# Queries and keys projected in transposed form, rotary in half-dimension banks, halves joined by SBUF transfers, norms by a product with ones

**Profile.** One profiled execution on the slowest core, in us unless ns is written; L12 is line 12 of the kernel. 1 busy time (PEld: TensorE's weight loads), 2 busy tenths in 40 slices (PEclk: granted clock), 3 DMA queues, 4 the chain that ended last, 5 costly groups with the idle time before them and its releaser, 6 DMA issues.

```text
span 1018.6 us, 28005 instructions; the slowest of 8 cores (1015.4 to 1018.6 us)
## 1 busy us (share of the span) xinstructions
PE 919.3 (90%) x8608; PEld 504.5 (50%) x8768; DVE 597.8 (59%) x1327; ACT 648.2 (64%) x713; POOL 506.6 (50%) x883
## 2 busy tenths in 40 slices
PE   1699999999999999999999999999999999999882
PEld 1245545454555555555554444555555555555441
DVE  4479876665565545554578877666656554444322
ACT  2034456665678878988933354675686788889850
POOL 8467755644544534444447766555554443333212
PEclk9999999999999999999999999999999999999986
DMA  9911110110110100110011111111111000000000
GB/s 195 154 26 43 63 42 26 41 63 24 39 45 22 44 22 32 34 43 22 23 43 42 43 43 43 43 43 43 43 43 43 23 22 23 22 22 3 22 21 21
DMA packets 14731, 42.22 MB, mean 41 GB/s; under 512 B 1472, under 2 KB 4704, under 8 KB 14592
## 3 DMA queue, kind: packets, MB, share of 16 engines
q1 hardware_dynamic: 9744, 34.22, 9.6%
q0 software_dynamic: 4848, 6.21, 4.4%
HBM read 29.85 MB, written 16.78 MB: 46 GB/s over the span
## 4 chain that ended last, share of the span: by engine, by line
PE 72%; DVE 8%; issue 8%; ACT 5%; POOL 3%; DMA 3%; DVEq 1%; POOLq 0%; ACTq 0%; SPq 0%
PE s_ps L657 19%; PE dn_ps L568 11%; PE dn_ps L675 11%; PE dn_ps L593 9%; PE dn_ps L636 9%; ACT e_s L896 5%; DMA wqkv_s<-wqkv 2%; PE dn_ps L577 2%; PE dn_ps L565 2%; PE dn_ps L621 1%; PE dn_ps L590 1%; PE dn_ps L633 1%; PE dn_ps L602 1%; DVE x1f L830 1%; DVE st L838 1%
## 5 line engine op out<-in xcount | busy, mean ns | idle before, releaser
L896 ACT ACTIVATE e_s<-s_ps,cbias 128x1024 bf16<-128x1024 f32 (+1 forms) x576 | 593.4, 1064 | 258.8 <-PE s_ps L657 239.6
L657 PE MATMUL s_ps<-qt_s,kt_s 128*128 128x512 bf16 x1026 | 310.9, 378 | 21.1 <-ACT e_s L896 10.3
L675 PEld LDWEIGHTS dn_ps<-v_s,e_s 128*128 128x128 bf16 x4268 | 183.7, 97 | 113.6 <-issue 36.2
L568 PE MATMUL dn_ps<-wqkv_s,xt_s 128*128 128x512 bf16 x657 | 204.6, 388 | 12.7 <-DMA wqkv_s<-wqkv 11.5
L675 PE MATMUL dn_ps<-v_s,e_s 128*128 128x65 bf16 x4268 | 204.2, 193 | 8.1 <-POOL e_s L966 2.6
L966 POOL TENSOR_SCALAR_AFFINE_SELECT e_s<-e_s 128x512 bf16<-128x512 bf16 x128 | 82.3, 643 | 127.1 <-ACT e_s L896 126.5
L657 PEld LDWEIGHTS s_ps<-qt_s,kt_s 128*128 128x128 bf16 x1088 | 86.4, 97 | 102.3 <-issue 64.1
L593 PE MATMUL dn_ps<-wffn_s,x1t 128*128 128x512 bf16 x482 | 129.9, 383 | 1.0 <-issue 0.3
L636 PE MATMUL dn_ps<-wo_s,ctxt 128*128 128x512 bf16 x467 | 120.9, 385 | 2.4 <-DVE ctxt L807 1.5
L959 POOL TENSOR_TENSOR rot<-pa,pb 128x256 bf16<-128x256 f32 (+1 forms) x96 | 70.5, 735 | 79.0 <-DVE pb L743 78.9
L568 PEld LDWEIGHTS dn_ps<-wqkv_s,xt_s 128*128 128x128 bf16 x696 | 65.3, 99 | 52.1 <-issue 6.0
(11 more groups left out here) (129 smaller groups left out, 979.6 us busy)
## 6 DMA issues: line engine op xcount, KB each, us to landing
xf<-x SPq DMA_DIRECT2D x32, 512.0 KB, 3.6
y<-x1f SPq DMA_DIRECT2D x32, 512.0 KB, 2.6
wqkv_s<-wqkv POOLq DMA_DIRECT2D x6, 512.0 KB, 25.7
wo_s<-wo POOLq DMA_DIRECT2D x2, 1024.0 KB, 37.6
bqkvb<-bqkv POOLq DMA_DIRECT2D x1, 384.0 KB, 9.9
cos_s<-costab SPq DMA_DIRECT2D x1, 256.0 KB, 6.6
sin_s<-sintab SPq DMA_DIRECT2D x1, 256.0 KB, 10.4
bob<-bo POOLq DMA_DIRECT2D x1, 256.0 KB, 28.9
```

The source lines that it names most:

```text
L568: mm = t.matmul(o, xt[g % 2][:, c * 128:(c + 1) * 128], wqkv[:, c * 1536 + nb * 512:c * 1536 + (nb + 1) * 512], start=False, stop=(c == 7))
L657: mm = t.matmul(ps[:, o + 512 * n:o + 512 * n + 512], ktv[:, j, kv_slot(g, blk)], qt[g % QT_BUFS][:, 4 * H * 128:(4 * H + 4) * 128], start ...
L675: mm = t.matmul(ps[:, o + h * 65:o + (h + 1) * 65], esb[:, es + (4 * n + h) * 128:es + (4 * n + h + 1) * 128], vsb[:, at:at + 65], start=( ...
L896: a.activation(out=esb[:, es:es + w], in_=ps[:, o:o + w], func=AF.Exp, scale=0.125, bias=cbias[g % 2][:, 0:1]).then_inc(a_e, 1)
```

**Timings so far.**

| what | value |
|---|---|
| median of 3 runs | 1020.93 us (1020.92 to 1105.53) |
| profiled execution, its own time | 1020.21 us |
| its span, slowest core | 1018.6 us |
| spans of the 8 cores | 1015.4 to 1018.6 us |
| PE busy | 919.3 us, 90% |
| ACT busy | 648.2 us, 64% |
| DVE busy | 597.8 us, 59% |
| POOL busy | 506.6 us, 50% |
| chain that ended last | PE 72%, DVE 8%, issue 8%, ACT 5%, POOL 3%, DMA 3% |

**Task.**

```python
# x: (16, 2048, 1024) float32; 16 query heads, 4 key/value heads, head size 64
def rotary(x, freqs):
    x1, x2 = x[..., ::2], x[..., 1::2]
    cos, sin = jnp.cos(freqs), jnp.sin(freqs)
    return jnp.concatenate([x1 * cos - x2 * sin, x1 * sin - x2 * cos], axis=-1)

h = layernorm(x)
q, k, v = h @ Wq + bq, h @ Wk + bk, h @ Wv + bv     # split in heads
q, k = rotary(q, freqs), rotary(k, freqs)
scores = q @ k.T / 8, causal mask, softmax over keys
x = x + layernorm((softmax @ v) @ Wo + bo)
h = layernorm(x)                                    # W_real, W_imag: 512 x 512, unfolded from G1, G2
x = x + layernorm(concat(h_r @ W_real.T - h_i @ W_imag.T + b_r, h_r @ W_imag.T + h_i @ W_real.T + b_i))
```

**Patch.** Q and k are projected with the weight as the stationary operand and the tokens moving, so that head dimensions stand on partitions: 64 products of 128 columns for q in two banks, 16 for k, and for v nine of 256 columns in the third bank. The host reorders the weight columns so that the even members of the rotary pairs of eight heads lie in one 128-row group and the odd ones in another. DVE adds the bias from PSUM into SBUF, then multiplies by cosines and by sines; POOL subtracts. The transposes of `rot`, their DVE copies and the product that spreads the bound are gone; twelve transfers from SBUF to SBUF for each tile bring the two halves of each head together in `qt` and `kt`. The rotary tables are loaded anew for each tile. The squared norms come from ten products of 128 columns with a matrix of ones; the bound is then on all partitions, and POOL scales it. The planner's entries and its constants follow.

```diff
-SINGLE_UNTIL = 5
+SINGLE_UNTIL = 4
+TAB_BUFS = 3
...
-    kn = dict(c=0.0, s=1.0, a=1.2, e=1.8, f=2.6, sboost=0.0)
+    kn = dict(c=-0.2, s=1.0, a=1.24, e=1.74, f=2.67, sboost=0.0)
...
                 elif name == "qkv":
                     nb, m = ev[2:]
-                    o = f32_of(ev[:3])
                     if m == 0:
                         if nb == 0:
                             t.wait_ge(v_xt, g + 1)
-                            if g == 0:
-                                t.wait_ge(s_bq, 16)
                         if g == 0:
                             t.wait_ge(s_wq[nb], 16 * 2)
                         wait_bank(ev[:3])
-                        t.matmul(o, r128[:], bqkvb[:, nb * 512:(nb + 1) * 512], start=True, stop=False)
+                    cols = wqkv_cols(nb, m)
+                    if nb < 2 or m < 2:
+                        for c in range(8):
+                            mm = t.matmul(f32_of(ev[:3], m * 128, (m + 1) * 128),
+                                          wqkv[:, c * 1536 + cols:c * 1536 + cols + 128],
+                                          xt[g % 2][:, c * 128:(c + 1) * 128],
+                                          start=(m == 0 and c == 0), stop=(nb < 2 and m == 3 and c == 7))
                     else:
-                        c = m - 1
-                        mm = t.matmul(o, xt[g % 2][:, c * 128:(c + 1) * 128],
-                                      wqkv[:, c * 1536 + nb * 512:c * 1536 + (nb + 1) * 512],
-                                      start=False, stop=(c == 7))
-                        if c == 7:
-                            mm.then_inc(p_qkv, 1)
+                        ov = f32_of(ev[:3], 256, 512)
+                        if m == 2:
+                            if g == 0:
+                                t.wait_ge(s_bq, 16)
+                            t.matmul(ov, r128[:], bvb[:], start=False, stop=False)
+                        for c in range(4 * (m - 2), 4 * (m - 1)):
+                            mm = t.matmul(ov, xt[g % 2][:, c * 128:(c + 1) * 128],
+                                          wqkv[:, c * 1536 + 1280:c * 1536 + 1536], start=False, stop=(c == 7))
+                    if m == 3:
+                        mm.then_inc(p_qkv, 1)
...
-                elif name == "qt":
-                    t.wait_ge(g_rot, 3 * g + 2)
+                elif name == "nrm":
+                    t.wait_ge(a_sq, 2 * (g + 1))
                     wait_bank(ev)
                     for c in range(8):
-                        mm = t.transpose(bf16_of(ev, c * 128, (c + 1) * 128), rot[g % 2][:, c * 128:(c + 1) * 128], eyeb[:])
-                    mm.then_inc(p_qt, 1)
-                elif name == "kt":
-                    t.wait_ge(g_rot, 3 * (g + 1))
-                    t.wait_ge(a_sq, 2 * (g + 1))
-                    if g == 0:
-                        t.wait_ge(s_eye, 16)
-                    wait_bank(ev)
-                    for c in range(2):
-                        t.transpose(bf16_of(ev, c * 128, (c + 1) * 128),
-                                    rot[g % 2][:, 1024 + c * 128:1024 + (c + 1) * 128], eyeb[:])
-                    ps, at = home(ev)
-                    for c in range(2):
-                        mm = t.transpose(ps[0:1, at + 256 + c * 128:at + 256 + (c + 1) * 128], qkp[g % 2][:, c:c + 1], eyef[:])
-                    mm.then_inc(p_kt, 1)
+                        t.matmul(f32_of(ev, 0, 128), ones[:], sqs[:, c * 128:(c + 1) * 128], start=(c == 0), stop=False)
+                    for c in range(8, 10):
+                        mm = t.matmul(f32_of(ev, 128, 256), ones[:], sqs[:, c * 128:(c + 1) * 128], start=False, stop=(c == 9))
+                    mm.then_inc(p_nrm, 1)
...
-                elif name == "bias":
-                    t.wait_ge(g_bound, g + 1)
-                    wait_bank(ev)
-                    t.matmul(f32_of(ev, 0, 1), eighth[:], bsq[:], start=True, stop=True).then_inc(p_bc, 1)
                 elif name == "s":
                     u = ev[1]
                     g, j, idx, blocks = UNITS[u]
                     ps, o = home(ev)
                     if idx == 0 and j == 0:
-                        t.wait_ge(v_qt, g + 1)
-                        t.wait_ge(v_kt, 2 * (g + 1))
-                        if g == 0:
-                            t.wait_ge(g_set, 2)
+                        t.wait_ge(s_qsh[g % 2], 64 * (g // 2 + 1))
+                        t.wait_ge(s_ksh[g % 2], 128 * (g // 2 + 1))
...
-                    w = 8 if nb < 2 else 4
+                    k = g % 2
                     ps, o = home(("qkv", g, nb))
                     v.wait_ge(p_qkv, q + 1)
-                    if q == 0:
-                        v.wait_ge(s_tab, 16 * 2)
-                    if q >= 3:
-                        v.wait_ge(g_rot, q - 2)
-                    src = bass.AP(ps, o, [[2048, 128], [64, w], [2, 32], [1, 2]])
-                    if nb == 2:
+                    if nb < 2:
+                        if q == 0:
+                            v.wait_ge(s_bqk, 16)
+                        if nb == 0:
+                            v.wait_ge(s_tab[g % TAB_BUFS], 16 * (g // TAB_BUFS + 1))
+                        if g >= 2:
+                            v.wait_ge(g_rq, g - 1)
+                        w, cosine, sine = 512, qc[k][nb], qs[k][nb]
+                        v.tensor_tensor(out=bass.AP(sine, 0, [[512, 128], [128, 4], [1, 128]]),
+                                        in0=bass.AP(ps, o, [[2048, 128], [128, 4], [1, 128]]),
+                                        in1=bass.AP(bqk, 4 * nb, [[10, 128], [1, 4], [0, 128]]), op=ALU.add).then_inc(v_add, 1)
+                    else:
                         if g >= KV_SLOTS:
                             v.wait_ge(p_av, UNITS_BEFORE[NT])
                         v.tensor_copy(out=bass.AP(vsb, kv_slot(g, i) * 260, [[KV_SLOTS * 260, 128], [65, 4], [1, 64]]),
                                       in_=bass.AP(ps, o + 256, [[2048, 128], [64, 4], [1, 64]])).then_inc(v_v, 1)
-                    v.tensor_tensor(out=bass.AP(pa[q % 3], 0, [[512, 128], [64, w], [2, 32], [1, 2]]), in0=src,
-                                    in1=bass.AP(cost, i * 32, [[512, 128], [0, w], [1, 32], [0, 2]]), op=ALU.mult)
-                    v.tensor_tensor(out=bass.AP(pb[q % 3], 0, [[512, 128], [64, w], [2, 32], [1, 2]]), in0=src,
-                                    in1=bass.AP(sint, i * 32, [[512, 128], [0, w], [1, 32], [0, 2]]),
+                        if g >= 2:
+                            v.wait_ge(g_rk, g - 1)
+                        w, cosine, sine = 256, kc[k], ks[k]
+                        v.tensor_tensor(out=bass.AP(sine, 0, [[256, 128], [128, 2], [1, 128]]),
+                                        in0=bass.AP(ps, o, [[2048, 128], [128, 2], [1, 128]]),
+                                        in1=bass.AP(bqk, 8, [[10, 128], [1, 2], [0, 128]]), op=ALU.add).then_inc(v_add, 1)
+                    v.wait_ge(v_add, q + 1)
+                    v.tensor_tensor(out=bass.AP(cosine, 0, [[w, 128], [128, w // 128], [1, 128]]),
+                                    in0=bass.AP(sine, 0, [[w, 128], [128, w // 128], [1, 128]]),
+                                    in1=bass.AP(tab[g % TAB_BUFS], 0, [[256, 128], [0, w // 128], [1, 128]]), op=ALU.mult)
+                    v.tensor_tensor(out=bass.AP(sine, 0, [[w, 128], [128, w // 128], [1, 128]]),
+                                    in0=bass.AP(sine, 0, [[w, 128], [128, w // 128], [1, 128]]),
+                                    in1=bass.AP(tab[g % TAB_BUFS], 128, [[256, 128], [0, w // 128], [1, 128]]),
                                     op=ALU.mult).then_inc(v_rot, 1)
...
-                elif name == "qtc":
-                    v.wait_ge(p_qt, g + 1)
-                    if g >= QT_BUFS:
-                        v.wait_ge(p_s, UNITS_BEFORE[g - QT_BUFS + 1])
-                    v.tensor_copy(out=qt[g % QT_BUFS][:], in_=bf16_of(("qt", g))).then_inc(v_qt, 1)
...
-                elif name == "ktc":
-                    v.wait_ge(p_kt, g + 1)
-                    if g >= KV_SLOTS:
-                        v.wait_ge(p_s, UNITS_BEFORE[NT])
-                    if g == 0:
-                        v.wait_ge(g_set, 2)
-                    ps = bf16_of(("kt", g), 0, 256)
-                    for b in range(2):
-                        v.tensor_copy(out=ktv[64 * b:64 * b + 64, b:4:2, kv_slot(g, i)],
-                                      in_=ps[64 * b:64 * b + 64, :].rearrange("p (c t) -> p c t", c=2)).then_inc(v_kt, 1)
                 elif name == "bmax":
-                    v.wait_ge(p_kt, g + 1)
+                    v.wait_ge(p_nrm, g + 1)
                     if g:
                         v.wait_ge(v_prod, g)
-                    ps, o = home(("kt", g))
-                    v.tensor_reduce(out=qkm[:], in_=bass.AP(ps, o + 256, [[2048, 1], [128, 2], [1, 128]]),
+                    ps, o = home(("nrm", g))
```

(104 more changed lines are left out.)

165 lines of the change are left out of this document (68 added, 97 removed).

**Estimate beforehand.** PE was taken to bound the kernel in nearly every stage. Saving 0.85 us a tile, 27 us over 32 tiles, with 2 us given back, made 1020.9 - 27 + 2 = 996 us, range 976 to 1018.

**Effect.** The kernel now needs 2.0% more time.

| kernel | median us | against the kernel before (95% interval) |
|---|---|---|
| before | 1020.92 | 1 |
| after | 1041.38 (1040.33 to 1041.70) | 1.0203 (1.0183 to 1.0223) |

The change makes the kernel 20.5 us slower; 996 us was forecast, with 976 to 1018 as the range. The profiled execution spans 1033.4 to 1040.0 us on the eight cores.

The account below looks back on a forecast made before the run.

Parts of the forecast that it names:

- The saving on PE: PE's projections, float32 transposes and one-column product: 0.85 us less a tile, 27 us over 32 tiles.
- I give 2 us back: DVE's lost q and k copies against its gained additions, plus transfers before the first score: 2 us added back.
- POOL subtracts as many elements as before: POOL's rotary subtraction: the same number of elements as before the change; no time was added for it.
- The way to the other side: Short tiles: DVE's longer chain arrives late, PE waits 3 us in 16 tiles, start 5 us longer; 1047 us, slower chance 0.15.
- a tile prepared ahead: Transfers between POOL's subtraction and the first score: a few microseconds, hidden except at the start.

**Why the prediction was wrong.**

**The saving on PE: right.** The step said that q and k projected with the weight stationary, products of 0.058 us for 128 columns, no float32 transposes and no one-column product take 27 us off PE. In the changed kernel 72 such products in a row took 4.18 us, which without the last one's own 0.22 us is 0.056 us each. With the multiplications reading PSUM and the additions taken out, PE of core 1 was busy for 903.8 us instead of 932.7, 28.9 us less, and with an order planned for that, 900.3, 32.4 us less; over the six cores whose products are all in the records the medians fell by 25.0 and 27.4 us, from 931.1 to 906.1 and 903.7. In the changed kernel itself only 16.8 us of it show. Part of the rest is the clock: between 50 and 950 us the kernel before had a granted clock of 1.00 on core 1, the changed one 0.98, and from 80 to 97 us, after a pause of PE, 0.50, the lower of the two levels. What stayed idle is the larger part of the miss: PE of core 1 idled 124.1 us instead of 84.6, so that what came off its work did not come off the time.

**"I give 2 us back" for DVE and the transfers: this step failed.** It saw that DVE was already at 41.56 of 50 us in the short tiles, set the copies that DVE loses against the additions it gains, and let that balance and the transfers together pass as 2 us. The balance was never summed. From the lines of operations of core 1: DVE loses 45.0 us (copies to `qt` and `kt` and of the bound), and gains 57.1 us of additions and 23.1 us on the multiplications (136.9 after, 113.8 before), 35.2 us more on balance. DVE's busy time, which counts the overlap of two instructions once, rises from 597.7 to 636.1 us, by 38.4 us, or 1.2 us a tile, and what was added lies between the projection and the score.

**The main cause** is that rotary work on DVE: an addition more for each bank, and multiplications with both operands in SBUF, which DVE and POOL pay for together. With the same instructions in the same order, and only the operand of the multiplications moved from SBUF back to PSUM, the kernel took 1029.8 us instead of 1041.4; without the additions as well it took 1013.2 us. The two are 28.1 us together, more than the 20.5 us by which the change lost, so that without them the change is a gain of 7.5 us (and leaves out the bias of q and k). On core 1 the span fell by 35.1 us between the changed kernel and the one without both, 23.0 us of it idle time of PE and 12.1 us its busy time, in which the clock has a part. The other way round, the kernel before with a copy from PSUM to SBUF put ahead of its multiplications, and nothing else of the change, took 1084.4 us, 64 us more. There the bank is also held for three DVE instructions instead of two, and how much of the 64 us that is was not tested.

**The multiplications' stretch was not thought of at all.** Both operands in SBUF looked like a detail. For 256 columns they cost 0.579 and 0.659 us on average, against 0.425 and 0.416 with one operand in PSUM, and a single one of 0.43 us of work that met POOL's subtraction took 1.49 us. POOL paid too: its busy time fell by 26.3 us when DVE read PSUM again, so that the sentence "POOL subtracts as many elements as before" was right and of no use. The Trainium skill ("SBUF — State Buffer", the sections "SBUF: two separate sides" and "Who interferes with whom") states that a DVE instruction with two SBUF inputs contends with a GpSimd instruction that reads SBUF, and that the one that starts second waits for the whole instruction of the other. The trace agrees: the multiplication that began at 56.42 us, with a subtraction under way until 57.64 us, ended at 57.91 us. By that page the price could have been looked for ahead of the result, in how often the two engines meet.

**The rest of the gain is in the order.** The kernel without the additions, in the order planned for three rotary instructions a bank, was at 1013.2 us; with an order planned for its own durations it took 1003.7 us. PE's idle time there, on core 1, is 97.2 us against 84.6 before; 32.4 us less of work and 12.6 us more of idle time make the 19.8 us by which the span of that core fell. Of those 12.6 us, 4.5 are waits of PE for the transfers of k from SBUF to SBUF; the rest was not taken apart. Both kernels are inside the forecast range of 976 to 1018 us, but both leave out the bias of q and k. Whether another order could make up for the additions, with the bias kept, was not tried. Of the 45.4 us between the forecast of 996 us and the measured 1041.4, 28.1 are the rotary work on DVE, 9.5 the order, and 7.7 stay open.

**The way to the other side was the one that happened, with a wrong price for the start.** The prediction's slower case was that DVE, nearly full in the short tiles, makes the chain late in the fixed order: 3 us of waiting in 16 tiles and a start longer by 5 us, 1047 us. The time was 1041.4 us, and PE idled 39.5 us longer. A slower kernel deserved more than the 0.15 that it was given. But the start was late by 22 us (first exponential at 82.0 instead of 60.0 us), not 5, and that cost little: with the bound put ahead of the rotary in the order the first exponential came at 61.4 us, and the kernel took 1036.8 us, 4.6 us less; in the kernel with multiplications from PSUM and no additions, the same edit moved it from 75.7 to 61.1 us and brought no gain (1015.6 against 1013.2 us, intervals that overlap).

**The transfers from SBUF to SBUF were free, but only in this kernel.** The forecast had a tile prepared ahead hide them. PE waited for none in the changed kernel; on core 1 the first score of a tile started at least 7.4 us after the last subtraction, and a transfer landed in 1.8 to 2.0 us. In the kernel without additions and with its own order, PE of core 1 waited 4.5 us for them, once for 3.0 us.

**What to carry to other kernels.**

Before a change that takes work from a bounding engine is priced by that engine alone, sum what it adds to the engine that feeds it, in microseconds for each tile: here 1.2 us more on a DVE that was 83% busy in the short tiles outweighed the 0.8 us that came off PE's work. When an elementwise step is moved from PSUM to SBUF, look at what the neighbour engine reads at that time; keep one operand of the two in PSUM if it can be had. A late first result is no loss by itself where the engine worked ahead meanwhile: compare the start of each tile along the whole run, not the first one.

**What the runs showed of the hardware that was not expected.**

- DVE and POOL slow each other in both directions. With DVE's multiplications on two SBUF operands, POOL's scaling of 128x1024 took 1.348 us on average instead of 1.189, and even its instruction of one element for each partition took 0.413 instead of 0.264 us.
- A stream of 128-column products, each with its own 128x128 weights, ran at 0.056 us each (72 in 4.18 us, less the last one's own 0.22), a quarter of the 0.22 us of a 512-column one: no loss to be seen for the narrow products at this width.
- Taking 21.5 us of stretch off DVE (and 26.3 off POOL) gave 11.6 us, taking 57 us of additions off gave 16.5 us, and adding 71 us to the kernel before cost 64 us: a microsecond of DVE was worth between 0.3 and 0.9 us. That the order around it makes the difference is likely, but was not shown.
